# Second attention of a vision tower: paired heads in row halves, division moved to the contexts

## Chip, cores and metric

The kernel runs on the eight cores of one Trainium2 chip. Each core does two of sixteen images and talks to no other. The metric is device time in microseconds of the slowest core.

## The reference, cut to what matters

A vision tower with 65 tokens of width 192 an image: patch embedding, a first attention, a four-layer block with attention and experts ("layer 0" to "layer 3" below), a second attention, and a last block of experts. The change is in the second attention, 12 heads of width 16. Every image's 65 tokens are queries; the keys and values are these 65 and 196 more rows made from `sc_token`, the same for all images, so a query has 261 keys.

```
x = _layernorm(h)                                    # (16, 65, 192)
xt = concatenate([x, broadcast(sc_token)], axis=1)   # (16, 261, 192)
q, k, v = (xt @ W_qkv) split in 12 heads of 16
attn = softmax(q @ k^T * 16 ** -0.5, axis=-1)
out = (attn @ v) heads joined, first 65 rows
h = h + out @ W_proj + b_proj
```

All numbers are 32-bit floats.

## The kernel before

Everything is written by hand: five queues (`block.sync`, `block.gpsimd`, `block.scalar`, `block.vector`, `block.tensor`), each in its own order, tied by semaphores. SyncE only streams weights. Tokens lie along the free axis: `xc` and `uT` are [128, 2, 130], 130 being two images of N = 65.

**Layout.** Heads are padded to HP = 32 partitions, four in a group of 128 (HG = 4), in NG = 3 groups. `qz` holds for every group and image four blocks of 65 queries; block x has the queries of head x in its own 32 partitions and zeros in the others. So a matmul of a block (the stationary side) against `kcat[:, g, i, :]` (128 partitions, 261 keys streamed) gives one head's scores, [65, 261]. PSUM is eight banks of 512 columns, `bank[:, b]`.

**Units.** A unit is two heads of one image, BU = 12 in all. `divmod(u, HB)` gives image and pair; unit u's scores lie in banks 2 (u % 3) and the next, so AHEAD = 3 units may be under way. Its steps:

1. TensorE, `b_scores`: two matmuls of 261 columns.
2. VectorE, `largest`: one maximum over both banks (L1122). Where the norm was not folded into the queries (`undivided(u)`, the blocks that ScalarE copied) a product with it follows (L1126).
3. ScalarE, `exps`: two exponentials into `bP` (L800), each with its sum read back by an accumulator read.
4. VectorE: reciprocal of the sums (L1133). GpSimdE: product of the probabilities with it, 65x522 (L607).
5. TensorE, `b_transposed`: six transposes of 65 rows into bank 6 (L1656), for the last three units into a score bank.
6. ScalarE: eviction of the 98x390 result to `bPT` (L809).
7. TensorE, `b_values`: three matmuls, 64 weight columns (the values of both heads), 130 streamed; of the 64 by 130 result each head needs its own quarter. ScalarE (L817) and VectorE (L1151) copy one head each to `yT`.

TensorE's loop is scores of u + 3, transposes of u, values of u - 1. Ahead of it stand the key, query and value projections of the 65 tokens; ScalarE copies two of the four query blocks (L679), VectorE scales the other two (L1110). Behind it `back` projects `yT` (six matmuls of 130 columns), VectorE adds the residual (L1154), and `ln_mean(3)` starts the last block. `keep_warm(n, b)` issues n matmuls whose result nobody reads. TensorE's matmuls are all recorded at L1194 (the helper `mm`), its transposes at L1656 here and L1400 in the layers; a 32-bit matmul leaves two records, a transpose one.

**Tiles elsewhere.** The layers' attention already uses 64-row operands in alternating halves (`values1`, "64*65") and 64-column weights ("128*64"); the first attention uses 32-column weights ("65*32"). `power_of` (L622, L624) makes an inverse from Ln and Exp; the first attention and the layers divide their contexts with it.

Of the kernel before, what the change touches and what calls it, by code (L numbers as in the profile page):

```python
# [25 lines left out]
N = NP + 1  # L26
# [5 lines left out]
HP = 32  # L32
# [108 lines left out]
def vit_tower(nc, a, out):  # L141
    ctx = ExitStack()
    with ctx:
# [105 lines left out]
        yT = qT[:, NG:2 * NG, :]  # L249
        vz = v[:, :, 0:HEADS * HP].rearrange("p i (h d) -> p i h d", h=HEADS)  # L250
# [90 lines left out]
        b_inv = sem("b_inv")  # L341
        b_nrm, b_nrmd = sem("b_nrm"), sem("b_nrmd")
        b_pt = sem("b_pt")
        b_pa = sem("b_pa")
        b_y = sem("b_y")
        b_ya, b_yd = sem("b_ya"), sem("b_yd")
# [22 lines left out]
        DVE_UNITS = (BU - 1,)  # L369
# [38 lines left out]
        def unit_and_sums(u):  # L408
            i, s = divmod(u, HB)
            return bP[:, i, 2 * s:2 * s + 2, 0:KEYS], sm[:, i, 2 * s:2 * s + 2].unsqueeze(2).broadcast_to([N, 2, KEYS])  # L410

        def undivided(u):

            return 2 * (u % HB) % HG < 2
# [5 lines left out]
        def own_head(u, x):  # L420

            i, s = divmod(u, HB)
            h = 2 * s + x
            r = slice(h % HG * HP, (h % HG + 1) * HP)
            return yT[r, h // HG, i * N:(i + 1) * N], bank[r, 7, x * N:(x + 1) * N]
# [99 lines left out]
        def _(pool):  # L525
# [89 lines left out]
        def _(act):  # L615
# [59 lines left out]
            def own_blocks(a0, a1, src, signal):  # L675

                for h in range(a0, a1):
# [104 lines left out]
            act.wait_ge(c_mem, 6)  # L782
# [6 lines left out]
            own_blocks(0, 2, bank[:, 3], b_qa)  # L789

            act.wait_ge(b_qkv, 3)
            act.activation(rq[:, :], bank[0:N, 6, 0:IMAGES], ACT.Copy, scale=DH ** -0.5).then_inc(b_rq, 1)
            act.wait_ge(b_rq, 1)

            def exps(u):
                i, s = divmod(u, HB)
                act.wait_ge(b_mx, u + 1)
                for k in range(2):
                    h = 2 * s + k
                    last = act.activation(bP[:, i, h, 0:KEYS], bank[0:N, 2 * (u % AHEAD) + k, 0:KEYS], ACT.Exp,  # L800
                                          scale=rq[:, i:i + 1] if undivided(u) else 1.0, bias=mx[:, i, h:h + 1], accum_out=sm[:, i, h:h + 1])
                last.then_inc(b_ex, 1)

            for u in range(AHEAD):
                exps(u)
            for u in range(BU + 1):
                if u < BU:
                    act.wait_ge(b_pt, u + 1)
                    act.activation(bPT[:, u % 2].rearrange("p t n -> p (t n)"), bank[0:SCH, transposed_bank(u), 0:KT * 2 * N],  # L809
                                   ACT.Copy).then_inc(b_pa, 1)  # L810
                if u + AHEAD < BU:
                    exps(u + AHEAD)

                if u >= 1:
                    act.wait_ge(b_y, u)
                    dst, src = own_head(u - 1, 0)
                    act.activation(dst, src, ACT.Copy).then_inc(b_ya, 1)  # L817
# [22 lines left out]
        def _(dve):  # L840
# [248 lines left out]
            dve.wait_ge(c_mem, 6)  # L1089
# [18 lines left out]
            for h in range(2, HG):  # L1108
                r = slice(h * HP, (h + 1) * HP)
                dve.scalar_tensor_tensor(qz[r, :, :, h * N:(h + 1) * N],  # L1110
                                         bank[r, 3, 0:NG * T].rearrange("p (g i n) -> p g i n", g=NG, i=IMAGES), DH ** -0.5,
                                         by_token(slice(h * HP, (h + 1) * HP)), ALU.mult, ALU.mult).then_inc(b_qd, 1)
            dve.wait_ge(b_qkv, 3)
            dve.tensor_copy(vp[:, :, :, 0:DH], bank[0:N, 5, 0:IMAGES * D].rearrange("p (i h d) -> p i h d", i=IMAGES, h=HEADS)
                            ).then_inc(b_vd, 1)

            def largest(u):
                i, s = divmod(u, HB)
                dve.wait_ge(b_s, u + 1)
                b0 = 2 * (u % AHEAD)  # L1120
                m = mx[:, i, 2 * s:2 * s + 2]
# [7 lines left out]
            def inverse(u):  # L1129
                i, s = divmod(u, HB)  # L1130
                dve.wait_ge(b_ex, u + 1)
                x = sm[:, i, 2 * s:2 * s + 2]
                dve.reciprocal(x, x).then_inc(b_inv, 1)  # L1133
                if u in DVE_UNITS:
                    dve.wait_ge(b_inv, u + 1)
                    p, x = unit_and_sums(u)
                    dve.tensor_tensor(p, p, x, ALU.mult).then_inc(b_nrmd, 1)

            for u in range(AHEAD):
                largest(u)  # L1140
                if u:
                    inverse(u - 1)
            for u in range(BU + 1):
                if u + AHEAD < BU:
                    largest(u + AHEAD)
                if u + AHEAD - 1 < BU:
                    inverse(u + AHEAD - 1)

                if u >= 1:
                    dve.wait_ge(b_y, u)  # L1150
                    dve.tensor_copy(*own_head(u - 1, 1)).then_inc(b_yd, 1)  # L1151
# [40 lines left out]
        def _(pe):  # L1192
# [126 lines left out]
            def values(b, w):  # L1319

                for i in range(IMAGES):
# [301 lines left out]
            keys_and_queries(4, wk, 3, loaded(pe, "b_q"), xc, 2, (b_qkv, b_qkv))  # L1623
            wait(pe, l_done, 2, 1)

            for i in range(IMAGES):
                mm(bank[0:N, 6, i:i + 1], ln_rstd[:, i * N:(i + 1) * N], ident[:, 0:1], True, True)
            pe.wait_ge(b_scd, 1)
            values(5, wv).then_inc(b_qkv, 1)

            def b_scores(u):
                i, s = divmod(u, HB)
                if u >= AHEAD:
                    pe.wait_ge(b_ex, u - AHEAD + 1)
                for k in range(2):
                    h = 2 * s + k
                    g, x = divmod(h, HG)
                    last = mm(bank[0:N, 2 * (u % AHEAD) + k, 0:KEYS], qz[:, g, i, x * N:(x + 1) * N], kcat[:, g, i, :], True, True)
                last.then_inc(b_s, 1)

            def b_transposed(u):
                i, s = divmod(u, HB)
                if 0 < u < BU - AHEAD:

                    pe.wait_ge(b_pa, u)
                if u > BU - AHEAD:

                    keep_warm(1, 6)
                if u in DVE_UNITS:
                    pe.wait_ge(b_nrmd, DVE_UNITS.index(u) + 1)  # L1650
                else:
                    pe.wait_ge(b_nrm, u + 1 - sum(k < u for k in DVE_UNITS))
                for t in range(KT):
                    for x in range(2):
                        k = (2 * t + x) * N
                        last = pe.transpose(bank[0:SCH, transposed_bank(u), k:k + N], bP[:, i, 2 * s + x, t * SCH:(t + 1) * SCH], ident[0:N, 0:N])  # L1656
                last.then_inc(b_pt, 1)

            def b_values(u):

                i, s = divmod(u, HB)
                pe.wait_ge(b_pa, u + 1)
                if u >= 2:
                    pe.wait_ge(b_ya, u - 1)
                    pe.wait_ge(b_yd, u - 1)
                half = s % 2 * D1
# [200 lines left out]
```

## Time and profile before

| | |
|---|---|
| median of 3 runs | 288.55 us (288.47 to 290.25) |
| the profiled execution | 290.32 us |
| its span, slowest core (0) | 288.6 us |
| spans of the eight cores | 281.7 to 288.6 us |
| mean granted TensorE clock | 0.976 (core 0) to 1.000 (core 1) |
| second attention, first scores to projection's end, core 0 | 234.66 to 265.87 us |

The profiled execution's time is 1.7 us above its span (what lies before the first and behind the last instruction). The granted clock is a share of 2.4 GHz: 0.50 is 1.2 GHz. All rows below are of core 0. Starts and durations of TensorE's rows overlap: the time a group takes in the queue is the distance from its start to the next group's start; the duration also holds the end of the pipeline.

### The profile page before, as it was taken

Reading aid. Unit: us, or ns where it says so; the run is one execution under the profiler, and the core shown is the slowest. Engines: PE = TensorE matmul, PEld = TensorE weight load, DVE = VectorE, ACT = ScalarE, POOL = GpSimd, SP = SyncE. Lnnn points to the kernel's source line nnn. Section 1 sums busy time; section 2 is a strip of 40 time slices with the busy share of each in tenths; the row PEclk is TensorE's granted clock in tenths of the full one; section 3 lists DMA queues with packets and bytes.
Section 4 is the critical chain, followed back from the end, with each engine's and each line's share of the span. In section 5 each row is a group of like instructions: output and inputs, shape, how many; then the busy total and the mean of one; then the engine's idle time right before and its main releaser. Section 6 shows DMA issues by size and latency. Waiting matters only on the chain.

```text
span 288.6 us, 7462 instructions; the slowest of 8 cores (281.7 to 288.6 us)
## 1 busy us (share of the span) xinstructions
PE 268.0 (93%) x2766; PEld 228.9 (79%) x2766; DVE 107.2 (37%) x287; ACT 105.2 (36%) x289; POOL 62.3 (22%) x81
## 2 busy tenths in 40 slices
PE   7799998999899999999899989999999888999985
PEld 7787974887498999987489748899999755778974
DVE  2235237432745212212843363531210355452341
ACT  2234035422534222402542253333221448782350
POOL 6100114021410323300402040023315106450000
PEclk9999997999999999999999977999999999999989
DMA  6956999999836497884328620525800000000000
GB/s 160 289 171 153 244 262 216 296 335 331 288 81 224 99 257 249 268 264 162 119 81 276 238 95 37 166 55 100 295 0 2 0 1 3 0 2 0 2 3 14
DMA packets 29442, 42.14 MB, mean 146 GB/s; under 512 B 13824, under 2 KB 21632, under 8 KB 29408
## 3 DMA queue, kind: packets, MB, share of 16 engines
q1 hardware_dynamic: 29264, 41.47, 48.5%
q8 instruction: 23, 0.38, 0.6%
q10 hardware_dynamic: 144, 0.20, 0.2%
q14 instruction: 11, 0.09, 0.1%
HBM read 41.56 MB, written 0.10 MB: 144 GB/s over the span
## 4 chain that ended last, share of the span: by engine, by line
PE 82%; DVE 5%; issue 4%; ACT 3%; DMA 3%; POOL 1%; SPq 0%; DVEq 0%; ACTq 0%; POOLq 0%
PE bank L1194 77%; DMA ring<-in_weights 3%; PE bank L1400 2%; DVE big L969 2%; PE bank L1656 1%; POOL big L574 1%; DVE mx L976 1%; ACT qT L726 1%; ACT big L717 1%; ACT big L800 1%; DVE mx L1122 0%; DVE kz L1110 0%; ACT big L689 0%; DVE xn L888 0%; ACT rstd L622 0%
## 5 line engine op out<-in xcount | busy, mean ns | idle before, releaser
L1194 PE MATMUL bank<-big,ring 128*128 128x130 f32 (+1 forms) x644 | 67.5, 284 | 0.4 <-DVE big L1184 0.3
L1194 PEld LDWEIGHTS bank<-big,ring 128*128 128x128 f32 (+1 forms) x644 | 61.3, 173 | 5.3 <-issue 3.3
L1194 PE MATMUL bank<-xn,ring 128*128 128x130 f32 (+1 forms) x384 | 35.7, 279 | 0.8 <-DVE xn L888 0.8
L1194 PEld LDWEIGHTS bank<-xn,ring 128*128 128x128 f32 (+1 forms) x384 | 33.6, 189 | 2.1 <-issue 1.1
L593 POOL TENSOR_TENSOR big<-big 128x390 f32<-128x390 f32 x16 | 17.6, 1117 | 64.9 <-ACT big L763 33.4
L1194 PE MATMUL bank<-ug,ring 128*128 128x130 f32 (+1 forms) x288 | 28.9, 282 | 0.5 <-DVE ug L962 0.5
L1076 DVE TENSOR_TENSOR big<-big 128x390 f32<-128x390 f32 x16 | 12.1, 768 | 42.2 <-ACT big L773 35.4
L1194 PEld LDWEIGHTS bank<-ug,ring 128*128 128x128 f32 (+1 forms) x288 | 25.8, 189 | 2.5 <-issue 1.5
L773 ACT ACTIVATE big<-bank 128x390 f32<-128x390 f32 x32 | 13.7, 502 | 34.9 <-PE bank L1194 34.9
L1194 PE MATMUL bank<-big,v 128*64 128x65 f32 (+3 forms) x312 | 21.0, 246 | 0.1
L1194 PE MATMUL bank<-mean_of 128*128 128x128 f32 x122 | 18.7, 305 | 1.9 <-DVE mean_half L850 1.6
L1194 PEld LDWEIGHTS bank<-big,v 128*64 128x64 f32 (+3 forms) x312 | 18.3, 144 | 2.5 <-issue 0.4
L555 POOL TENSOR_SCALAR ug_next<-uT,vec 128x130 f32<-128x130 f32 x14 | 8.4, 615 | 51.8 <-DVE ug L962 45.7
L574 POOL TENSOR_TENSOR big<-big,mx 65x390 f32<-65x390 f32 x16 | 13.3, 834 | 28.9 <-DVE mx L976 28.9
L1194 PE MATMUL bank<-ring,ug 128*65 128x384 f32 (+1 forms) x64 | 19.4, 541 | 0.0
L1194 PEld LDWEIGHTS bank<-mean_of 128*128 128x128 f32 x122 | 16.8, 215 | 2.7 <-issue 2.5
L1400 PEld LDWEIGHTS bank<-cst,big 65*65 65x65 f32 x96 | 7.8, 154 | 12.0 <-issue 11.7
L607 POOL TENSOR_TENSOR big<-big,sm 65x522 f32<-65x522 f32 x11 | 11.6, 1055 | 22.9 <-DVE sm L1133 22.9
L717 ACT ACTIVATE big<-big 65x390 f32<-65x390 f32 x16 | 8.4, 525 | 20.8 <-POOL big L574 20.8
L701 ACT ACTIVATE sq<-uT 128x130 f32<-128x130 f32 x16 | 4.8, 311 | 28.9 <-DVE uT L952 28.5
L1400 PE MATMUL bank<-cst,big 65*65 65x65 f32 x96 | 9.9, 246 | 5.3 <-ACT big L717 5.3
L1194 PE MATMUL bank<-big,kz 128*65 128x261 f32 x48 | 12.6, 392 | 1.3 <-ACT big L800 0.9
(183 smaller groups left out, 349.1 us busy)
## 6 DMA issues: line engine op xcount, KB each, us to landing
ring<-in_weights SPq DMA_DIRECT2D x51, 576.0 KB, 7.0
ring<-in_weights SPq DMA_DIRECT2D x19, 384.0 KB, 5.4
ring<-in_weights SPq DMA_DIRECT2D x4, 128.0 KB, 3.9
ring<-in_weights SPq DMA_DIRECT2D x1, 480.0 KB, 6.7
ring<-in_weights SPq DMA_DIRECT2D x10, 48.0 KB, 3.1
ring<-in_weights SPq DMA_DIRECT2D x7, 64.0 KB, 3.5
ring<-in_weights SPq DMA_DIRECT2D x1, 292.0 KB, 2.6
ring<-in_weights SPq DMA_DIRECT2D x3, 96.0 KB, 2.4
```

Of the source, the lines that this page charges most:

```text
L555: pool.tensor_scalar(ug_next[:, c, :], uT[:, c, :], vecs(gain, 2 * layer + c), None, ALU.mult).then_inc(n_next.sem, 1)
L574: return pool.tensor_tensor(p, p, x[:, i, h * HB:(h + 1) * HB].unsqueeze(2).broadcast_to([N, HB, N]), op)
L593: pool.tensor_tensor(x, x, over(cwb[:, e, :], FH), ALU.mult).then_inc(e_mulp.sem, 1)
L607: pool.tensor_tensor(p, p, x, ALU.mult).then_inc(b_nrm, 1)
L701: act.activation(sq[:, c, :], uT[:, c, :], ACT.Square).then_inc(n_sq.sem, 1)
L717: act.activation(P[:, h, i, :], P[:, h, i, :], ACT.Exp).then_inc(p_exp.sem, 1)
L726: act.activation(qT[:, h * FH:(h + 1) * FH, :], chunks(bank[:, h], FH), ACT.Copy).then_inc(q_ev.sem, 1)
L773: act.activation(hid[:, slot(e), s * FH:(s + 1) * FH, :], chunks(bank[:, (0, 4)[e % 2] + s], FH), ACT.Gelu).then_inc(e_act.sem, 1)
L969: dve.scalar_tensor_tensor(P[:, h, i, :], bank[0:N, u, 0:HB * N], rcol[:, i:i + 1], bias[:, h * HB:(h + 1) * HB, :].rearrange("p h k -> p ...
L1076: dve.tensor_tensor(x, x, over(cwb[:, e, :], FH), ALU.mult).then_inc(e_muld.sem, 1)
L1194: return pe.matmul(dst, lhs, rhs, start=start, stop=stop)
L1400: last = pe.transpose(bank[0:N, u, k * N:(k + 1) * N], P[:, h, i, k * N:(k + 1) * N], ident[0:N, 0:N])
```

## The change

Eight edits, all in the second attention:

1. **Pairs.** A unit is heads k and k + 2 of a group, which lie in partitions 0 to 63 and 64 to 127. `PAIRS` lists them: image 0 first all k = 0, then all k = 1; image 1 group by group. Each score matmul uses its 64 partitions alone.
2. **Values.** Each head has its own 32 weight columns, and its context lands in its own 32 partitions of bank 7, all three groups and both images side by side (6 x 65 columns). Six matmuls of 65 columns a unit.
3. **Division at the contexts.** Column 16 of every head's values is 1, so row 16 of a context is the sum of the probabilities. The accumulator reads, L1133 and L607 are gone. VectorE copies the raw contexts (`raw`), TensorE spreads row 16 over the head's partitions with `pick` (`b_totals`), ScalarE forms Ln and Exp to `bR` (`inverse`), GpSimdE multiplies. For the last two units the sums are made from `bPT` by matmuls with ones (`b_sums`), and VectorE multiplies straight from PSUM.
4. **Evictions.** ScalarE evicts the transposes of even units, VectorE those of odd ones.
5. **First units.** The first scores wait for ScalarE's query blocks and the keys; VectorE's are waited for later. The value projection of image 1 stands behind the first three scores, then `keep_warm(2, 6)`, then the first transposes.
6. **Banks.** Queries are projected to bank 6, the norm's column to 3, values to 7.
7. **Projection.** It accumulates group by group; only the last third waits for the last two units. The `keep_warm` ahead of it and those ahead of the last two transposes are gone.
8. **GpSimdE** writes the ones of the values and builds `pick` (from `ug_next`), both ahead of the stage.

```
-        DVE_UNITS = (BU - 1,)
+        PAIRS = [(0, g, k) for k in range(2) for g in range(NG)] + [(1, g, k) for g in range(NG) for k in range(2)]
...
         def undivided(u):
-            return 2 * (u % HB) % HG < 2
+            return PAIRS[u][2] == 0
...
+        def heads_of(u):
+            i, g, k = PAIRS[u]
+            return [(g * HG + x, slice(x * HP, (x + 1) * HP)) for x in (k, k + 2)]
+
+        def context(i, g0=0, g1=NG):
+            return yT[:, g0:g1, i * N:(i + 1) * N], bank[:, 7, (i * NG + g0) * N:(i * NG + g1) * N].rearrange("p (g n) -> p g n", g=g1 - g0)
+
+        NORMED = ((0, 0, NG), (1, 0, NG - 1), (1, NG - 1, NG))
+        R_BANKS = (6, 1, 3)
...
+            pool.wait_ge(c_mem, 6)
+            pool.memset(v[:, :, 0:2 * HEADS * HP].rearrange("p i (h d) -> p i h d", d=HP)[:, :, :, DH:DH + 1], 1.0).then_inc(c_mem, 1)
             wait(pool, y_0, OUTS[f"f{LAYERS - 1}"], 1)
             pool.memset(bP[:, :, :, KEYS:], 0.0)
-            for u in range(BU):
-                if u in DVE_UNITS:
-                    continue
-                pool.wait_ge(b_inv, u + 1)
-                p, x = unit_and_sums(u)
-                pool.tensor_tensor(p, p, x, ALU.mult).then_inc(b_nrm, 1)
+            pool.tensor_copy(pick.rearrange("p (x c) -> p x c", x=HG), ident[:, DH::HP].unsqueeze(2).broadcast_to([128, HG, HP])).then_inc(c_mem, 1)
+            for k in range(2):
+                i, g0, g1 = NORMED[k]
+                pool.wait_ge(b_inv, k + 1)
+                pool.wait_ge(b_raw, k + 1)
+                y, _ = context(i, g0, g1)
+                pool.tensor_tensor(y, y, bR[:, g0:g1, i * N:(i + 1) * N], ALU.mult).then_inc(b_nrm, 1)
...
-            own_blocks(0, 2, bank[:, 3], b_qa)
+            own_blocks((0, 2), bank[:, 6], b_qa)
...
+            def inverse(k):
+                i, g0, g1 = NORMED[k]
+                act.wait_ge(b_sum, k + 1)
+                power_of(bR[:, g0:g1, i * N:(i + 1) * N], bank[:, R_BANKS[k], 0:(g1 - g0) * N].rearrange("p (g n) -> p g n", g=g1 - g0), -1.0, 0.0, 1.0, b_inv)
...
+            exps(0)
+            for u in range(0, BU, 2):
+                exps(u + 1)
+                if u == BU - 2:
+                    inverse(0)
+                act.wait_ge(b_pt, u + 1)
+                act.activation(bPT[:, 0].rearrange("p t n -> p (t n)"), bank[0:SCH, transposed_bank(u), 0:KT * 2 * N],
+                               ACT.Copy).then_inc(b_pa, 1)
+                if u + 2 < BU:
+                    exps(u + 2)
+            inverse(1)
+            inverse(2)
...
+            def raw(k):
+                dve.wait_ge(b_y, (HB, 2 * HB - 2)[k])
+                dve.tensor_copy(*context(*NORMED[k])).then_inc(b_raw, 1)
             for u in range(AHEAD):
                 largest(u)
+            dve.wait_ge(b_qkv, 4)
+            dve.tensor_copy(vp[:, :, :, 0:DH], bank[0:N, 7, 0:IMAGES * D].rearrange("p (i h d) -> p i h d", i=IMAGES, h=HEADS)
+                            ).then_inc(b_vd, 1)
+            for u in range(BU):
+                if u + AHEAD < BU and not u % 2:
+                    largest(u + AHEAD)
+                if u % 2:
+                    if u == BU - 1:
+                        raw(1)
+                    dve.wait_ge(b_pt, u + 1)
+                    dve.tensor_copy(bPT[:, 1].rearrange("p t n -> p (t n)"), bank[0:SCH, transposed_bank(u), 0:KT * 2 * N]).then_inc(b_pd, 1)
+                    if u + AHEAD < BU:
+                        largest(u + AHEAD)
+                if u == HB:
+                    raw(0)
+            dve.wait_ge(b_y, BU)
+            dve.wait_ge(b_inv, 3)
+            dve.tensor_tensor(y, x, bR[:, g0:g1, i * N:(i + 1) * N], ALU.mult).then_inc(b_end, 1)
...
             def b_scores(u):
+                for j in range(2):
+                    r, x = slice(j * D1, (j + 1) * D1), k + 2 * j
+                    last = mm(bank[0:N, 2 * (u % AHEAD) + j, 0:KEYS], qz[r, g, i, x * N:(x + 1) * N], kcat[r, g, i, :], True, True)
...
             def b_values(u):
+                rows_evicted(u)
+                if u == HB:
+                    pe.wait_ge(b_raw, 1)
+                at = (i * NG + g) * N
+                for t in range(KT):
+                    rows, terms = probabilities(u, t)
+                    for h, r, p in terms:
+                        last = mm(bank[r, 7, at:at + N], vsp[:, t, h, :] if t < 2 else vz[0:N, i, h, :], p, t == 0, t == KT - 1)
+                last.then_inc(b_y, 1)
...
+            for u in range(AHEAD):
+                if u == 1:
+                    pe.wait_ge(b_rq, 1)
+                b_scores(u)
+            values(7, wv, (1,)).then_inc(b_qkv, 1)
             pe.wait_ge(b_qd, 2)
+            keep_warm(2, 6)
+            b_transposed(0)
             for u in range(BU + 1):
                 if u + AHEAD < BU:
                     b_scores(u + AHEAD)
+                if u == 1:
+                    pe.wait_ge(b_vd, 1)
+                if 0 < u < BU:
                     b_transposed(u)
+                if u == BU - 1:
+                    b_totals(1)
+                if u >= BU - 1:
+                    last = b_sums(u - 1)
+                    if u == BU:
+                        last.then_inc(b_sum, 1)
                 if u >= 1:
                     b_values(u - 1)
+                if u == BU - AHEAD:
+                    b_totals(0)
             w = loaded(pe, "b_o")
-            keep_warm(3, 4)
+            pe.wait_ge(b_nrm, 2)
+            for k in range(NG):
+                if k == NG - 1:
+                    pe.wait_ge(b_end, 1)
+                for c in range(2):
+                    at = (2 * k + c) * D0
+                    last = mm(bank[:, c, 0:T], w[:, at:at + D0], yT[:, k, :], k == 0, k == NG - 1)
+                    if k == NG - 1:
+                        last.then_inc(y[c].sem, 1)
```

## Rows read from the trace of the kernel before

**Rows 1.** The page: the chain that ended last, shares of the span by engine.
```profile
PE 82%; DVE 5%; issue 4%; ACT 3%; DMA 3%; POOL 1%; SPq 0%; DVEq 0%; ACTq 0%; POOLq 0%
```

**Rows 2.** By stage: length; busy of PE, PEld, DVE, ACT, POOL; granted clock; DMA.
```profile
234.00:240.00 6.00, 4.29 (x21) 2.23 (x20) 3.93 (x10) 2.47 (x10) 1.12 (x2) 1.00 0.00 0
240.00:258.00 18.00, 17.59 (x134) 12.77 (x132) 9.21 (x29) 14.91 (x53) 9.42 (x9) 1.00 0.01 2
```

**Rows 3.** Timeline of the start: us, duration, engine, line, operation, count, idle before.
```profile
232.63 1.00 ACT L679 ACTIVATE kz<-bank 32x390 f32<-32x390 f32 x2 [0.80 <-PE bank L1194]
...
233.20 1.16 DVE L1110 SCALAR_TENSOR_TENSOR kz<-bank,ln_rstd 32x390 f32<-32x390 f32 x2
...
234.66 2.83 PE L1194 MATMUL bank<-big,kz 128*65 128x261 f32 x12 [0.42 <-DVE kz L1110]
235.83 0.70 DVE L1122 TENSOR_REDUCE mx<-bank 65x2 f32<-65x522 f32 x1 [0.89 <-PE bank L1194]
236.70 0.23 DVE L1126 TENSOR_SCALAR mx<-mx,rq 65x2 f32<-65x2 f32 x1 [0.18 <-DVE mx L1122]
...
238.64 1.05 POOL L607 TENSOR_TENSOR big<-big,sm 65x522 f32<-65x522 f32 x1 [13.98 <-DVE sm L1133]
...
239.84 0.52 PE L1656 MATMUL bank<-cst,big 65*98 65x65 f32 x6 [0.40 <-POOL big L607]
```

**Rows 4.** Timeline of one step of the loop, TensorE alone.
```profile
242.91 1.09 PE L1194 MATMUL bank<-big,kz 128*65 128x261 f32 x4
243.84 0.51 PE L1656 MATMUL bank<-cst,big 65*98 65x65 f32 x6
244.28 0.88 PE L1194 MATMUL bank<-big,v 98*64 98x130 f32 x6
245.09 1.09 PE L1194 MATMUL bank<-big,kz 128*65 128x261 f32 x4
```

**Rows 5.** Timeline of the tail, TensorE alone.
```profile
258.16 0.55 PE L1656 MATMUL bank<-cst,big 65*98 65x65 f32 x6
...
264.36 1.51 PE L1194 MATMUL bank<-qT,ring 128*128 128x130 f32 x12
```

**Rows 6.** Timeline, tiled matmuls of the first attention and of layer 1.
```profile
26.04 0.54 PE L1194 MATMUL bank<-big,v 65*32 65x65 f32 x24
...
26.50 0.94 PE L1194 MATMUL bank<-mean_of 128*128 128x128 f32 x6
...
75.88 1.51 PE L1194 MATMUL bank<-ring,ug 64*65 64x384 f32 x8
77.32 0.57 PE L1400 MATMUL bank<-cst,big 65*65 65x65 f32 x6
...
78.20 0.52 PE L1194 MATMUL bank<-big,v 128*64 128x65 f32 x12
78.65 0.57 PE L1400 MATMUL bank<-cst,big 65*65 65x65 f32 x6
```

**Rows 7.** Second attention's groups by form (busy, mean ns); then layer 1's timeline.
```profile
L800 ACT ACTIVATE big<-bank,mx,rq 65x261 f32<-65x261 f32 x12 | 6.7, 559 | 4.3 <-DVE mx L1126 4.3
...
L809 ACT ACTIVATE big<-bank 98x390 f32<-98x390 f32 x12 | 5.9, 494 | 3.0 <-PE bank L1656 2.9
...
77.99 0.56 DVE L1014 COPY big<-bank 65x390 f32<-65x390 f32 x1 [0.48 <-PE bank L1400]
...
78.83 0.33 ACT L622 ACTIVATE big<-bank 128x195 f32<-128x195 f32 x1
```

**Rows 8.** Layer 3: stretches of 1 us as in Rows 2; then the timeline.
```profile
168.00:169.00 1.00, 0.53 (x8) 0.49 (x9) 0.90 (x2) 0.33 (x2) 0.83 (x1) 1.00 0.00 0
170.00:171.00 1.00, 1.00 (x6) 0.22 (x3) 0.58 (x2) 0.95 (x3) 0.09 (x1) 0.50 0.00 0
176.00:177.00 1.00, 1.00 (x18) 0.97 (x16) 0.36 (x1) 0.40 (x2) 0.00 (x0) 0.63 0.03 8
...
173.14 0.92 PE L1400 MATMUL bank<-cst,big 65*65 65x65 f32 x6
```

More of the change, by code:

```diff
@@ L673, in ln_block, with own_blocks @@
                 inverse_root(ln_rstd[:, :], bank[:, 7, 0:T], eps5, l_rs)
-            def own_blocks(a0, a1, src, signal):
-                for h in range(a0, a1):
+            def own_blocks(heads, src, signal):
+                for h in heads:
                     r = slice(h * HP, (h + 1) * HP)
@@ L797, in exps @@
                 act.wait_ge(b_mx, u + 1)
                 for k in range(2):
-                    h = 2 * s + k
-                    last = act.activation(bP[:, i, h, 0:KEYS], bank[0:N, 2 * (u % AHEAD) + k, 0:KEYS], ACT.Exp,
-                                          scale=rq[:, i:i + 1] if undivided(u) else 1.0, bias=mx[:, i, h:h + 1], accum_out=sm[:, i, h:h + 1])
+                    last = act.activation(bP[:, i, s + k, 0:KEYS], bank[0:N, 2 * (u % AHEAD) + k, 0:KEYS], ACT.Exp,
+                                          scale=rq[:, i:i + 1] if undivided(u) else 1.0, bias=mx[:, i, s + k:s + k + 1])
@@ L1317, in keys_and_queries, with values @@
                 last_q.then_inc(signals[1], 1)
-            def values(b, w):
-                for i in range(IMAGES):
+            def values(b, w, images=range(IMAGES)):
+                for i in images:
                     dst, n = bank[0:N, b, i * D:(i + 1) * D], slice(i * N, (i + 1) * N)
@@ L1655, in b_transposed, with probabilities @@
                         k = (2 * t + x) * N
-                        last = pe.transpose(bank[0:SCH, transposed_bank(u), k:k + N], bP[:, i, 2 * s + x, t * SCH:(t + 1) * SCH], ident[0:N, 0:N])
+                        last = pe.transpose(bank[0:SCH, transposed_bank(u), k:k + N], bP[:, i, s + x, t * SCH:(t + 1) * SCH], ident[0:N, 0:N])
                 last.then_inc(b_pt, 1)
-            def b_values(u):
[L1661 to L1666, printed above, removed]
-                f, f1 = s * D1, n + s * D1
-                dst = bank[half:half + D1, 7, 0:2 * N]
-                for j in range(2):
-                    mm(dst, v[0:SCH, j, f1:f1 + D1], bPT[:, u % 2, j, :], j == 0, False)
-                mm(dst, v[0:N, i, f:f + D1], bPT[0:N, u % 2, 2, :], False, True).then_inc(b_y, 1)
+            def probabilities(u, t):
+                rows = SCH if t < 2 else N
+                return rows, [(h, r, bPT[0:rows, u % 2, t, j * N:(j + 1) * N]) for j, (h, r) in enumerate(heads_of(u))]
@@ new lines, in b_sums @@
+            def b_sums(u):
+                rows_evicted(u)
+                for t in range(KT):
+                    rows, terms = probabilities(u, t)
+                    for h, r, p in terms:
+                        last = mm(bank[r, R_BANKS[2], 0:N], ones[0:rows, 0:HP], p, t == 0, t == KT - 1)
+                return last
+            def b_values(u):
+                i, g, _ = PAIRS[u]
+                rows_evicted(u)
+                if u == HB:
+                    pe.wait_ge(b_raw, 1)
+                at = (i * NG + g) * N
+                for t in range(KT):
+                    rows, terms = probabilities(u, t)
+                    for h, r, p in terms:
+                        last = mm(bank[r, 7, at:at + N], vsp[:, t, h, :] if t < 2 else vz[0:N, i, h, :], p, t == 0, t == KT - 1)
+                last.then_inc(b_y, 1)
```

112 lines of the change are left out of this document (32 added, 80 removed).

## The prediction

> **What bounds the kernel now.** The page's chain of work comes first: TensorE holds 82% of the span [rows 1], so time is won where TensorE's queue gets shorter or waits less. The second attention is read next, in the table by stage: from 240 to 258 us TensorE is busy 17.59 of 18.00 us, ScalarE 14.91, VectorE 9.21, GpSimdE 9.42, at a granted clock of 1.00, and from 234 to 240 us, before the loop is filled, only 4.29 of 6.00 [rows 2]. So this stage has two parts with different limits: a start bound by latency, and a loop bound by TensorE.
>
> The start, in order of time [rows 3]: the first scores begin at 234.66, 0.30 behind VectorE's two query blocks (233.20 + 1.16 = 234.36); the first maximum starts 1.17 later, its product with the norm ends at 236.93, the exponentials run to 238.2, GpSimdE divides from 238.64 to 239.69, and the first transposes start at 239.84. One step of the loop [rows 4]: scores start at 242.91, transposes at 243.84, values at 244.28, the next scores at 245.09. So 0.93 + 0.44 + 0.81 = 2.18 us for two heads, with no gap on TensorE. The tail [rows 5]: the first unit without new scores is transposed at 258.16, the projection starts at 264.36 and ends at 264.36 + 1.51 = 265.87.
>
> **The change: what one unit costs TensorE.** The loop's rows [rows 4] fit four cycles of the granted 2.4 GHz for each streamed column, 1.67 ns: two scores of 261 columns make 0.87, and 0.93 is seen; three values of 130 columns make 0.65, and 0.81 is seen, 0.16 more, which I take for leaving the 64-column tiles.
>
> Scores in row halves: the pair of heads now sits in partitions 0 to 63 and 64 to 127 and writes two banks. Layer 1 shows such matmuls [rows 6]: four of 64 rows and 384 columns, alternating halves, last from 75.88 to the next start at 77.32, 1.44 us. One after the other they would take 2.56; two at a time 1.28, so 0.16 is left for leaving the tiled shape. For 261 columns: 261 x 4 / 2.4 = 0.44, plus 0.16 = 0.60 (0.93 before). Values with 32-column weights: six matmuls of 65 columns, two at a time. Six of 64-column tiles last 0.45 (78.20 to 78.65) [rows 6], that is 3 x 0.108 = 0.33 and 0.12 for leaving; twelve of 32-column tiles last 0.46 with four at a time (26.04 to 26.50) [rows 6], 0.33 plus 0.13. I take 0.33 + 0.16 = 0.49 (0.81 before). Transposes: 0.44 from start to start; a group of six lasts 0.51 to the end of its pipeline behind whole-array work [rows 4] and 0.57 behind tiled work [rows 6]; here they stand behind tiled scores, so 0.44 to 0.50, and I take 0.47. Sum 0.60 + 0.47 + 0.49 = 1.56 us a unit instead of 2.18. The bounds: 0.44 + 0.44 + 0.33 and 0.05 a shape change below (1.3), both pairs in series above (0.87 + 0.16 + 0.47 + 0.65 + 0.16 = 2.31).
>
> The Trainium skill (TensorEngine Tiling, Key Properties) says that changing the tiling mode, not just the tile, drains TensorE. The rows agree with 0.12 to 0.16 for leaving a tiled shape. The unit goes from two shapes to three; were a full 0.16 also paid on leaving the transposes, where I pay 0.03, the end would be 1.4 us later, 281.7.
>
> **Do the other engines keep up with 1.56?** VectorE for two units: two maxima of 0.70, one unit's wait and product 0.41 (0.17 + 0.24), one eviction of a 98x390 tile, a 65x390 copy is 0.56 [rows 7]: 2.4, or 1.2 a unit. ScalarE for two units: two exponentials with a norm at 0.56, two without, taken no longer, one eviction at 0.49 [rows 7]: at most 2.7, 1.4 a unit; it loses the accumulator reads, one head copy a unit and half the evictions. GpSimdE's 1.05 a unit leaves the loop. The transposes share bank 6: unit u+1 can only start when u is evicted, 0.17 + 0.56 + 0.25 = 0.98 behind u's end, and values and scores between fill 0.49 + 0.60 = 1.09. A slack of 0.1: TensorE stays the bound, narrowly. So the fewer ScalarE and VectorE instructions are worth nothing by themselves.
>
> **The walk through the queues.** Latencies from [rows 3]: scores' last issue to VectorE 0.24 (1.17 - 0.93), VectorE to ScalarE 0.1, an engine to TensorE 0.15 to 0.30; I take 0.22 behind ScalarE, 0.25 behind VectorE.
>
> Start. The first scores need ScalarE's two query blocks (heads 0 and 2 of each group) and not VectorE's: 232.63 + 1.00 + 0.22 = 233.85 (234.66 before). Only one image's value projection stands ahead. First maximum 233.85 + 0.60 + 0.24 = 234.69; VectorE is free at 234.36, so its query blocks hide under the scores. With 0.70 + 0.17 + 0.24 the maximum is ready at 235.80, the exponentials run from 235.89 to 236.91 (2 x 0.56 - 0.1), and the transposes start 0.22 later at 237.13, since the reciprocal and the 1.05 of GpSimdE are gone. The second value projection (0.67) and two warming matmuls (0.43) end at 236.75 and hide there; without that gap they would cost 1.1. Instead of 239.84: **2.7 us gained**, 1.1 by the earlier maximum, 1.6 by the missing division.
>
> Loop to unit 9's transposes, the first without new scores. Queue: nine transposes, nine scores, eight values, 9 x 0.47 + 9 x 0.60 + 8 x 0.49 = 13.55, none of them waiting by the sums above: 237.13 to 250.68. Before 239.84 to 258.16, 18.32: **4.8 us gained**.
>
> Tail. Unit 9 0.47 and values 0.49 to 251.64; the sums' broadcast of image 0 (195 columns, 0.33 + 0.1) to 252.07; transposes 10, values 9, transposes 11 to 253.50. The second broadcast needs VectorE's raw copy of ten units' contexts (0.25 and about 0.3, half a [rows 7] copy) and TensorE's wake (0.25): 253.81. Broadcast 0.32, sums 0.38, values 0.49, sums 0.38 to 255.38, values to 255.87. The first two thirds of the projection need GpSimdE's product: Ln 0.33 [rows 7], an Exp of the same tile taken alike, 0.45 and 0.34 with the handover between, and about 0.5 on GpSimdE (1.05 for 522 elements a partition) are done by 255.9, four matmuls of 0.22 end at 256.8. The last third hangs on Ln, Exp and VectorE's product behind the sums of unit 11, about 1.6 us behind 255.38: 257.0; two matmuls and the pipeline: 257.59. From 250.68 that is 6.9, before 258.16 to 265.87 7.7: **0.8 us gained**. Work added there (two broadcasts, two sums, 1.5 us) eats most of what shorter units save; the head copies and three groups of warming matmuls go. The two residual additions now come together and not one behind the other matmul group: 0.1 lost, an estimate from [rows 5]: there the second follows a matmul group of 0.7.
>
> GpSimdE's new memset and copy (48 and 128 elements a partition) lie in its idle time before 226 us and cost nothing; in the stage's path they would cost a few tenths. No DMA is added or moved. Behind the stage nothing changes.
>
> Sum: 2.7 + 4.8 + 0.8 - 0.1 = **8.2 us**. The profiled execution took 290.32 with a span of 288.6, 1.77 above the median, equal to the slowest timed run; I carry the difference over: 290.3 - 8.2 = 282.1, and from the median **280.3 us**.
>
> **The rivals.**
> *Eviction or drain binds.* The slack at bank 6 is 0.1 us. If the 98-partition eviction takes 0.7 and each handover 0.08 more, the walk ends 1.6 later, 281.9; with 0.33 for leaving a tiled shape (a drain twice that of the rows) 3.6 later, 283.9. For it: three engines meet in each unit. Against: the rows.
> *One kind of pair runs in series*, for instance since the value pairs write one bank: scores in series add 4.8 (285.1), values 4.2 (284.5). Against: layers and first attention pair in the same way and overlap [rows 6].
> *Both in series, the change doing nothing of what it says for TensorE*: 2.31 a unit, and the walk ends 0.7 behind the old end, 289.3.
> *The clock falls* (the slower side). In layer 3 the granted clock went to 0.50, 1.2 GHz, behind a stretch in which TensorE was busy about half of the time, stayed there into the stretch from 176 to 177 (0.63), and the six transposes took 0.92 [rows 8]. At that clock a unit costs 0.87 + 0.16 + 0.79 + 0.65 + 0.16 = 2.63 (streams doubled; transposes 0.92 less the pipeline's end), more than the old unit at full clock; each such unit takes back 1.07, so from 7.7 of 12 units (20 us) at the low clock the kernel is slower, and with all twelve it takes 293. One fall as long as that one, up to 7 us, costs 1.07 / 2.63 of its length, up to 2.9: 281.9 for 4 us, 283.2 for 7. For it: shorter matmuls. Against: the stretch 234 to 240, less busy than the new start, kept 1.00 [rows 2].
>
> **How the numbers follow.** Forecast (278 to 281.5) 0.62; eviction or drain (281.5 to 284) 0.13; one fall 0.09; one kind in series 0.07; both in series 0.05; low clock throughout 0.04. Below: with 0.05 for a shape change the walk ends 2.0 earlier, 278.3, and the last evictions could be hidden better: 278. Above, to leave no more than 2 in 10 out, 285.2, which takes in the rivals up to one kind in series. A measurement of this kernel tells about 1% (2.9 us) from no change: faster 0.90, same 0.05 (both in series), slower 0.05.
>
> **What will show it.** Scores of consecutive units 1.5 to 1.6 apart; the pair of score matmuls starting almost together; first transposes 2.7 earlier against the end of the block before; TensorE with no wait in the loop, ScalarE and VectorE each waiting once per two units; stage end 8.2 earlier. I am wrong if TensorE waits on the evictions, if pairs start 0.4 apart, or if PEclk shows low tenths here.

## The result, and the profile after

The changed kernel took 280.11 us (median of 4, 278.84 to 281.33), the kernel before 289.35 (288.47 to 290.25) beside it: ratio 0.968, 95% interval 0.961 to 0.975, faster. The forecast was 280.3 (278.0 to 285.2). The profiled execution took 279.23 us with a span of 277.4 (core 0 again; all cores 272.4 to 277.4, before 281.7 to 288.6). Executions in which the cores of a die showed a lower granted clock and took clearly longer than the others are left out of every median and ratio here.

The chain of the page, to lay beside [rows 1]: TensorE still holds it.
```profile
PE 81%; issue 4%; ACT 4%; DVE 4%; DMA 3%; POOL 1%; SPq 0%; DVEq 0%; ACTq 0%; POOLq 0%
```
The stage in three stretches, core 0, columns as in [rows 2]: start, loop, tail. In the loop TensorE has no idle time at all, from 239.51 to 248.71 every step takes 1.53, and the granted clock is 1.00 throughout.
```profile
230.00:236.40 6.40, 5.85 (x51) 4.36 (x51) 4.15 (x9) 3.01 (x8) 0.00 (x0) 1.00 0.00 1
236.40:249.60 13.20, 13.20 (x186) 8.35 (x186) 9.34 (x20) 9.33 (x23) 0.00 (x0) 1.00 0.01 3
249.60:256.20 6.60, 6.28 (x113) 5.48 (x109) 2.20 (x6) 3.93 (x12) 0.95 (x2) 1.00 0.01 2
```
The start, core 0, to lay beside [rows 3]: first scores, their maximum, the second value projection, the exponentials, the first transposes.
```profile
233.26 1.54 PE L1199 MATMUL bank<-big,kz 64*65 64x261 f32 x12 [0.20 <-ACT kz L683]
234.02 0.70 DVE L1124 TENSOR_REDUCE mx<-bank 65x2 f32<-65x522 f32 x1 [0.19 <-PE bank L1199]
...
234.73 0.86 PE L1199 MATMUL bank<-ring,uT 128*65 128x192 f32 x4
...
235.22 2.02 ACT L803 ACTIVATE big<-bank,mx,rq 65x261 f32<-65x261 f32 x4 [1.91 <-DVE mx L1128]
...
236.38 0.52 PE L1657 MATMUL bank<-cst,big 65*98 65x65 f32 x6 [0.35 <-ACT big L803]
```
One step of the loop, TensorE alone, to lay beside [rows 4]: 0.59 + 0.47 + 0.47 = 1.53 us a unit.
```profile
246.59 0.66 PE L1199 MATMUL bank<-big,kz 64*65 64x261 f32 x4
247.18 0.55 PE L1657 MATMUL bank<-cst,big 65*98 65x65 f32 x6
247.65 0.54 PE L1199 MATMUL bank<-big,v 98*32 98x65 f32 x12
248.12 0.66 PE L1199 MATMUL bank<-big,kz 64*65 64x261 f32 x4
```
The tail, to lay beside [rows 5]: unit 9's transposes; the sums of unit 10 (behind them the values of unit 10 and the sums of unit 11 run interleaved); the values of unit 11; GpSimdE's last product; the projection; VectorE's product for its last third.
```profile
249.65 0.55 PE L1657 MATMUL bank<-cst,big 65*98 65x65 f32 x6
...
252.95 0.54 PE L1199 MATMUL bank<-big,ones 98*32 98x65 f32 x12
...
253.82 0.51 PE L1199 MATMUL bank<-big,v 98*32 98x65 f32 x12
254.01 0.42 POOL L611 TENSOR_TENSOR qT<-qT 128x130 f32<-128x130 f32 x1 [1.10 <-ACT qT L628]
...
254.57 1.58 PE L1199 MATMUL bank<-qT,ring 128*128 128x130 f32 x12 [0.24 <-POOL qT L611]
254.77 0.22 DVE L1156 TENSOR_TENSOR qT<-bank,qT 128x65 f32<-128x65 f32 x1 [1.62 <-ACT qT L628]
```

To compare kernels whose work ahead of the stage ran differently, I count stage times from the same matmul, the norm's second moment just ahead of the stage (core 0: 230.35 before, 229.83 after), to the projection's end. On the eight cores of one kernel this agrees within 0.02 us where nothing else is said.

| us, core 0 | before | after | gained | predicted |
|---|---|---|---|---|
| to the first scores | 4.31 | 3.43 | 0.88 | 0.81 |
| to the first transposes | 9.49 | 6.55 | 2.94 | 2.7 |
| from there to unit 9's transposes | 18.32 | 13.27 | 5.05 | 4.8 |
| from there to the projection's end | 7.71 | 6.50 | 1.21 | 0.8 |
| stage | 35.52 | 26.32 | 9.2 | 8.3 without the additions |

The span of core 0 fell by 11.2: 0.5 ahead of the stage, 9.2 in it, and 1.5 behind it, where 1.2 lie in the last block, at another clock. The end of the last block, before and then after (columns as in [rows 2]):
```profile
277.00:288.60 11.60, 8.20 (x78) 7.12 (x78) 2.76 (x7) 1.79 (x4) 0.00 (x0) 0.85 0.04 10
```
```profile
267.00:277.40 10.40, 6.68 (x78) 5.72 (x78) 2.76 (x7) 2.12 (x5) 0.00 (x0) 1.00 0.04 11
```
The same 78 matmul records, 1.2 us shorter. Which cores meet such a fall differs from run to run, so medians of one kernel wander by about 1 us, and the experiments are read by their stage times.

### The profile page after: what moved, and what is told of

It is laid out like the page before. It is cut to its first block, busy times and chain, and to the rows that moved or that the text cites. A ratio compares the mean times of both kernels' runs of the same rounds, so it can differ in the third digit from the quotient of the medians.

```text
span 277.4 us, 7544 instructions; the slowest of 8 cores (272.4 to 277.4 us)
## 1 busy us (share of the span) xinstructions
PE 258.3 (93%) x2860; PEld 220.5 (79%) x2860; DVE 105.7 (38%) x271; ACT 99.0 (36%) x253; POOL 52.3 (19%) x74
## 4 chain that ended last, share of the span: by engine, by line
PE 81%; issue 4%; ACT 4%; DVE 4%; DMA 3%; POOL 1%; SPq 0%; DVEq 0%; ACTq 0%; POOLq 0%
PE bank L1199 76%; DMA ring<-in_weights 3%; PE bank L1405 3%; PE bank L1657 2%; DVE big L975 2%; POOL big L575 1%; DVE mx L982 1%; ACT qT L730 1%; ACT big L721 1%; ACT big L839 1%; ACT big L803 0%; ACT big L693 0%; DVE xn L894 0%; ACT kz L683 0%; ACT rstd L626 0%
## 5 line engine op out<-in xcount | busy, mean ns | idle before, releaser
L1199 PE MATMUL bank<-big,ring 128*128 128x130 f32 (+1 forms) x644 | 65.9, 280 | 0.4 <-DVE big L1189 0.3
L1199 PEld LDWEIGHTS bank<-big,ring 128*128 128x128 f32 (+1 forms) x644 | 59.8, 170 | 5.2 <-issue 3.1
L1199 PE MATMUL bank<-mean_of 128*128 128x128 f32 x116 | 17.0, 299 | 1.9 <-DVE mean_half L856 1.6
L1199 PEld LDWEIGHTS bank<-mean_of 128*128 128x128 f32 x116 | 15.6, 211 | 2.1 <-issue 1.9
L1199 PE MATMUL bank<-big,v 128*64 128x65 f32 (+2 forms) x384 | 16.8, 230 | 0.0
L1199 PEld LDWEIGHTS bank<-big,v 128*64 128x64 f32 (+2 forms) x384 | 15.1, 132 | 1.9
L975 DVE SCALAR_TENSOR_TENSOR big<-bank,rcol,bias 65x390 f32<-65x390 f32 x16 | 9.8, 612 | 8.2 <-PE bank L1199 8.2
L1199 PE MATMUL bank<-big,ones 128*64 128x195 f32 (+3 forms) x104 | 11.9, 341 | 0.2
```

The costliest lines, as they stand in the source:

```text
L975: dve.scalar_tensor_tensor(P[:, h, i, :], bank[0:N, u, 0:HB * N], rcol[:, i:i + 1], bias[:, h * HB:(h + 1) * HB, :].rearrange("p h k -> p ...
L1199: return pe.matmul(dst, lhs, rhs, start=start, stop=stop)
```

## The experiments

Each starts from the changed kernel and changes what its diff shows. "Stage" is against its 26.32 us.

| | stage | median us | ratio to before, run beside it (95%) |
|---|---|---|---|
| e1, scores on whole rows | +3.21 | 283.08 | 0.984 (0.980 to 0.988) |
| e2, values head by head | +1.35 | 280.0 | 0.973 (0.969 to 0.976) |
| e3, old start | +0.72 | 279.09 | 0.969 (0.965 to 0.972) |
| e4, product in each unit | +5.55 to +5.70 | 285.75 | 0.992 (0.988 to 0.995) |
| e5, ScalarE evicts alone | +0.09 | 279.83 (2 runs) | 0.966 (0.961 to 0.972) |
| e6, with accumulator reads | +0.34 | 278.58 (2 runs) | 0.962 (0.957 to 0.967) |
| e7, four value tiles at once | -0.73 to -0.62 | 277.86 | 0.960 (0.957 to 0.963) |
| e8, no warming matmuls | 0.00 | 279.62 | 0.966 (0.958 to 0.974) |
| e9, e4 with TensorE kept busy | +3.21 to +3.25 | 281.01 (one run) | |
| e10, e7 with an earlier copy | -0.65 to -0.54 | 279.08 | 0.964 (0.958 to 0.970) |
| e11, the changed kernel again | 0.00 | 279.69 | 0.968 (0.963 to 0.973) |

**Are the pairs what shortens a unit?** e1 streams all 128 rows for each score, so the two halves can't run side by side:
```
-                    r, x = slice(j * D1, (j + 1) * D1), k + 2 * j
+                    r, x = slice(0, 128), k + 2 * j
```


> Only the score matmuls change back to all 128 partitions (the other rows of the query block are zeros). Theory A, TensorE's queue sets the loop and the two scores of a unit run side by side in row halves: a pair costs 0.93 again instead of 0.59, the transposes 0.44 instead of 0.475, the loop's unit 1.84 instead of 1.53, and with the start the stage is 3.4 us longer, some 283.5. Theory B, the loop gained because ScalarE, VectorE and GpSimdE were relieved: under 1 us longer.

Two steps of its loop, core 1: scores take 0.93 again, transposes behind them 0.44, values still 0.47.
```profile
238.63 1.09 PE L1199 MATMUL bank<-big,kz 128*65 128x261 f32 x4
239.56 0.51 PE L1657 MATMUL bank<-cst,big 65*98 65x65 f32 x6
240.00 0.54 PE L1199 MATMUL bank<-big,v 98*32 98x65 f32 x12
240.47 1.09 PE L1199 MATMUL bank<-big,kz 128*65 128x261 f32 x4
```
So row halves save 0.34 a unit, and the transposes pay 0.03 for standing behind a tiled shape. Of the 3.21 lost, 0.64 lie in the start and 2.57 in the loop.

What the shapes cost can be read here too. The Trainium skill (TensorEngine Tiling (Array Packing), Key Properties) says that changing the tiling mode drains TensorE. The rows agree, but each change has its own price. The full 0.16 that the prediction weighed for leaving the transposes is not there: they take 0.475 in the changed kernel and 0.44 here and in the kernel before. Leaving a tiled shape costs 0.155 behind scores (0.59 for a stream of 0.435) and 0.145 behind values (0.47 for one of 0.325). Entering one is not free either. In e1's start, core 1, scores on whole rows follow the transposes, which then take 0.34 from start to start, 0.10 less than where tiled values follow (read from rows alone, no run isolates it):
```profile
235.63 0.51 PE L1657 MATMUL bank<-cst,big 65*98 65x65 f32 x6
235.97 1.93 PE L1199 MATMUL bank<-big,kz 128*65 128x261 f32 x8
```
The kernel before paid this 0.10 as well, in its 0.44 ahead of 64-column values; so the third shape adds only the 0.03.

e2 issues one head's three values and then the other's:
```
-                for t in range(KT):
-                    rows, terms = probabilities(u, t)
-                    for h, r, p in terms:
+                for j in range(2):
+                    for t in range(KT):
+                        rows, terms = probabilities(u, t)
+                        h, r, p = terms[j]
```


> The six value matmuls of a unit are issued head by head (three into one column tile, then three into the other) and not in turn. If matmuls run side by side only with the neighbour in the queue, one of the three pairs is left: 5 x 0.108 + 0.13 = 0.67 instead of 0.47, 2.7 us longer over the stage, some 282.8. Rival, TensorE finds the partner further down the queue: no change within 0.3 us of stage.

Its values take 0.61 (core 0):
```profile
240.01 0.67 PE L1199 MATMUL bank<-big,v 98*32 98x65 f32 x12
240.62 0.66 PE L1199 MATMUL bank<-big,kz 64*65 64x261 f32 x4
```
Both expectations missed: 0.61 less 0.145 for leaving is some four streams of 0.108 in a row, where all pairs would be three and none six. The order matters, and two pairs still run side by side. The single records of this group show which. A head's third matmul has 65 rows, the others 98, and each matmul leaves two records. The first head's third starts at 240.27, behind six records of 98 rows (240.02 to 240.24), though only four of them are the first head's. So the second head's first matmul, whose first record starts at 240.16, ran beside the first head's second (240.15) and ahead of a matmul that stands before it in the queue; its third (240.41) ran alone, as the first head's first did.

**What is the start worth?** e3 projects both images' values first and waits for VectorE's query blocks, as before:
```
-            values(7, wv, (0,))
+            values(7, wv).then_inc(b_qkv, 1)
...
+            pe.wait_ge(b_qd, 2)
             for u in range(AHEAD):
...
-            values(7, wv, (1,)).then_inc(b_qkv, 1)
-            pe.wait_ge(b_qd, 2)
```


> The first scores wait for VectorE's query blocks again and both value projections stand ahead of them; nothing else. Theory A: the first scores start 0.9 later, so do the first transposes, and the loop and tail are unchanged: stage 0.9 longer. Rival, the start is hidden behind something else (the maxima of the second and third unit): under 0.3 longer.

First scores 4.15 instead of 3.43 from the start of the count, first transposes 7.27 instead of 6.56, and nothing is given back later: 0.72 of the 0.9 expected.

**What is the missing division worth?** e4 puts a product of 65x522 by ones on GpSimdE back between each unit's exponentials and its transposes; it changes no value:
```
+            for u in range(BU):
+                i, s = u // HB, 2 * (u % HB)
+                pool.wait_ge(b_ex, u + 1)
+                p = bP[:, i, s:s + 2, 0:KEYS]
+                pool.tensor_tensor(p, p, ones[0:N, 0:2].unsqueeze(2).broadcast_to([N, 2, KEYS]), ALU.mult).then_inc(b_one, 1)
...
-                pe.wait_ge(b_ex, u + 1)
+                pe.wait_ge(b_one, u + 1)
```


> GpSimdE multiplies each unit's probabilities (65x522, 1.05 us) again, here by ones, ahead of the transposes; reciprocal and accumulator reads stay away. Theory A: the start is 1.2 us longer, in the loop the product hides behind 1.53 of TensorE, and the tail pays about 0.9 once: 2 us in all, stage 2.1 longer. Rival, the division's removal is what carries the gain: a loop unit becomes longer than 1.6 and the stage 4 us or more longer.

The start lost 1.20, as expected. The loop lost 1.02, and there I expected nothing: steps alternate between 1.50 and 1.86. Its rows on core 1: the transposes of one unit, ScalarE's eviction of them, its next exponentials, GpSimdE's products and the transposes that wait for them; then the last such wait.
```profile
247.01 0.52 PE L1663 MATMUL bank<-cst,big 65*98 65x65 f32 x6 [0.26 <-POOL big L611]
...
247.62 0.50 ACT L824 ACTIVATE big<-bank 98x390 f32<-98x390 f32 x1 [1.23 <-PE bank L1663]
...
248.01 1.02 ACT L809 ACTIVATE big<-bank,mx,rq 65x261 f32<-65x261 f32 x2
...
249.17 2.07 POOL L611 TENSOR_TENSOR big<-big,ones 65x522 f32<-65x522 f32 x2 [1.29 <-ACT big L809]
...
250.37 0.52 PE L1663 MATMUL bank<-cst,big 65*98 65x65 f32 x6 [0.26 <-POOL big L611]
...
253.73 0.52 PE L1663 MATMUL bank<-cst,big 65*98 65x65 f32 x6 [0.83 <-POOL big L611]
```
The exponentials end at 249.03, the product at 250.2, the transposes start at 250.37. ScalarE evicts every second unit and only then forms the exponentials of the unit two further on. So this chain, from one unit's transposes (247.01) to those of the unit two further on (250.37), takes 3.36, and two steps of 1.53 no longer hold it. By the expectation's own terms the rival held: the mean step is 1.68 and the stage 5.6 longer, though not all of this is the product's own. Whether another order of ScalarE's queue would hide the product wasn't tried. In the tail a wait of 0.83 follows, and then the clock falls. Three stretches of core 1, columns as in [rows 2]:
```profile
253.00:254.00 1.00, 0.27 (x5) 0.30 (x6) 0.00 (x0) 0.72 (x3) 1.00 (x2) 1.00 0.00 0
...
255.00:256.00 1.00, 1.00 (x9) 0.65 (x9) 0.69 (x2) 0.00 (x0) 0.10 (x1) 0.65 0.00 0
256.00:257.00 1.00, 1.00 (x25) 1.00 (x28) 0.00 (x0) 0.59 (x2) 0.00 (x0) 0.50 0.06 16
```
On this core TensorE was busy 0.27 of one microsecond, 0.97 of the next, and then the granted clock went to 0.50. It went to 0.50 in the tail of all eight cores, and the projection took 2.97 instead of 1.58 on six of them (2.38 and 2.67 on the others). e9 tells the product and the clock apart: e4 with four `keep_warm` matmuls in the gaps of the tail.
```
+                    if u > BU - AHEAD:
+                        keep_warm((3, 1)[u - BU + AHEAD - 1], 1)
                     b_transposed(u)
```


> As e4, with three warming matmuls ahead of the transposes of unit 10 and one ahead of unit 11's, in the gaps where TensorE waits for GpSimdE. Theory: 1.4 or more of e4's 5.6 us was the clock, which fell to 0.50 there on every core because TensorE stood idle; with the gaps filled the granted clock stays 1.00, the projection takes 1.58 instead of 2.97, and the stage is 1.3 to 2 us shorter than e4's. Rival, the clock falls whatever stands in the gaps: the stage is as long as e4's or longer by the four matmuls.

The stretch from 250 to 262 in e4 and then in e9, core 1 of each:
```profile
250.00:262.00 12.00, 10.85 (x131) 9.38 (x130) 4.04 (x9) 4.31 (x12) 4.22 (x6) 0.72 0.01 1
```
```profile
250.00:262.00 12.00, 11.70 (x154) 10.88 (x153) 2.92 (x12) 4.31 (x16) 2.10 (x4) 1.00 0.01 3
```
With the clock held at 1.00 on all cores the stage is 29.53 to 29.57. So the product costs 3.2 by itself (1.20 start, 1.02 loop, 1.0 tail), and the fall that it brings about another 2.4. e9 was executed once, with the same picture on all eight cores.

**Does sharing the evictions or dropping the reads matter?** e5 lets ScalarE evict every unit, e6 puts the accumulator reads back:
```
-            for u in range(0, BU, 2):
-                exps(u + 1)
+            for u in range(BU):
+                if u + 1 < BU:
+                    exps(u + 1)
...
-                act.activation(bPT[:, 0].rearrange("p t n -> p (t n)"), bank[0:SCH, transposed_bank(u), 0:KT * 2 * N],
+                act.activation(bPT[:, u % 2].rearrange("p t n -> p (t n)"), bank[0:SCH, transposed_bank(u), 0:KT * 2 * N],
...
-                    dve.tensor_copy(bPT[:, 1].rearrange("p t n -> p (t n)"), bank[0:SCH, transposed_bank(u), 0:KT * 2 * N]).then_inc(b_pd, 1)
```


> ScalarE evicts the transposes of all units, VectorE none; else as changed. ScalarE then has about 1.06 + 0.25 = 1.3 us a unit against TensorE's 1.53. Theory A, TensorE's queue is the bound and the sharing is worth nothing by itself: stage within 0.5 us. Rival, ScalarE's copy now stands behind two exponentials for every unit, bank 6 comes free late, and TensorE waits: 1 to 3 us longer, steps above 1.6.

```
-                                          scale=rq[:, i:i + 1] if undivided(u) else 1.0, bias=mx[:, i, s + k:s + k + 1])
+                                          scale=rq[:, i:i + 1] if undivided(u) else 1.0, bias=mx[:, i, s + k:s + k + 1], accum_out=sm[:, i, s + k:s + k + 1])
```


> Each exponential also reads its sum back again (0.19 us of ScalarE each), nobody uses it; 1.06 + 0.4 = about 1.5 us of ScalarE a unit. Theory A: 0.2 at the start and no wait in the loop, stage under 0.6 longer. Rival, the loop has no slack on ScalarE: steps of 1.6 and more, 1.5 us or more longer.

In e5's loop ScalarE is busy 11.30 of 13.20 us instead of 9.33, and TensorE still all of it (core 4; columns as in [rows 2]):
```profile
236.40:249.60 13.20, 13.20 (x186) 8.35 (x186) 8.25 (x16) 11.30 (x27) 0.00 (x0) 1.00 0.01 3
```
e6 lost 0.19 in the start, 0.10 in the first step and 0.05 in the tail, nothing in the loop's other steps.

**How near is the next bound?** e7 runs the values of both units of a group in all four 32-column tiles at once, every second step:
```
                 for t in range(KT):
-                    rows, terms = probabilities(u, t)
-                    for h, r, p in terms:
+                    for v_ in (u, u + 1):
+                        rows, terms = probabilities(v_, t)
+                        for h, r, p in terms:
...
-            for u in range(BU + 1):
+            for u in range(BU):
```
with four buffers for the evicted transposes, both images' units in groups of two (k = 0, then k = 1), and the orders of ScalarE, VectorE and the tail to fit.

> Values of two units (k = 0 and k = 1 of a group, both images ordered so) are issued together, so that four 32-column tiles are busy at once; probabilities get four buffers. TensorE's own sum falls from 1.53 to 1.3 a unit. If TensorE's queue alone is the bound: steps average 1.3, stage 2 us or more shorter. Theory A with its narrow slack: transposes share bank 6, eviction and handover take 0.98 behind 0.475 of transposes, so the step cannot fall below 1.455: stage 0.3 to 1.0 shorter, with TensorE waiting 0.4 in every second step.

Core 5, TensorE and the two evictions of bank 6:
```profile
239.02 0.55 PE L1657 MATMUL bank<-cst,big 65*98 65x65 f32 x6
239.50 0.66 PE L1199 MATMUL bank<-big,kz 64*65 64x261 f32 x4
...
239.66 0.50 ACT L819 ACTIVATE bPT<-bank 98x390 f32<-98x390 f32 x1 [0.77 <-PE bank L1657]
...
240.41 0.52 PE L1657 MATMUL bank<-cst,big 65*98 65x65 f32 x6 [0.26 <-ACT bPT L819]
240.86 0.55 PE L1199 MATMUL bank<-bPT,v 98*32 98x65 f32 x24
...
241.04 0.56 DVE L1143 COPY bPT<-bank 98x390 f32<-98x390 f32 x1 [0.74 <-PE bank L1657]
...
241.34 0.66 PE L1199 MATMUL bank<-big,kz 64*65 64x261 f32 x4
241.93 0.55 PE L1657 MATMUL bank<-cst,big 65*98 65x65 f32 x6
```
Twelve value matmuls take 0.48, as long as six did. TensorE's own work falls to some 1.3 a unit, the mean step only to 1.455, and two different bounds make this mean. The step from 240.41 to 241.93 is full of TensorE's own work, 0.45 + 0.48 + 0.59 = 1.52. In the step from 239.02 to 240.41 there are no values, and the transposes wait for ScalarE's eviction of bank 6: it ends at 240.16, they start 0.25 later, 1.39 in all. So bank 6 allows 1.39 behind ScalarE's eviction, 0.14 below the changed kernel's 1.53. Behind VectorE's, which takes 0.06 more, it would be 1.45 with the same 0.25, an estimate. That the mean equals the 0.475 + 0.98 of the expectation is chance. e10, with VectorE's copy of the raw contexts one maximum earlier, was meant to shorten e7's tail:

> As e7, and VectorE copies image 0's raw contexts ahead of the maximum of unit 10 instead of behind it, since e7's trace has TensorE waiting 0.20 for that copy. If that wait is all: the stage is 0.1 to 0.2 shorter than e7's 25.6. Rival, the maximum comes 0.25 later and so do exponentials and transposes of unit 10: no change or 0.1 longer.

It missed, and its rival held: the stage is 25.67 to 25.78 where e7's is 25.59 to 25.70, about 0.1 longer. Splitting each eviction between two engines, which aims at the wait for bank 6, wasn't tried.

**Controls.** e8 leaves out `keep_warm(2, 6)`; e11 is the changed kernel unaltered, beside e10.

> The two warming matmuls ahead of the first transposes are left out. Theory A: they lie in a gap, nothing changes (stage within 0.05). Rival, the clock: without them the granted clock falls in the stage and the loop's steps go to 2.6 for some microseconds, 1.6 to 3 us longer.

> The changed kernel itself, on the same chip as e10, to measure e10 against it. Stage 26.32 on every core again; device time 0.4 to 0.9 us above e10's if the stage alone decides, else the cores' clock behind the stage blurs it.

Both have the stage of the changed kernel to 0.01 us at clock 1.00; the two matmuls of e8 filled a gap that cost nothing. e10's median lies 0.6 below e11's on the same chip, as its stage does (0.54 to 0.65).

## Why the prediction was right, and where it was off

**Unit.** 1.56 predicted, 1.53 measured, each part within 0.02. e1 shows the score pairing. The value pairing is read from the rows, 0.47 where the kernel before had 0.81, and e2 shows that it hangs on the order; no run puts the old 64-column values back.

**Start.** First scores 0.88 against 0.81, first transposes 2.94 against 2.7. Two exponentials behind each other took 1.16 to TensorE's start (235.22 to 236.38), not 1.24, and the first maximum started 0.76 behind the first scores, not 0.84. Of the 2.94, e3 accounts for 0.72, e4 for 1.20, e1 for 0.64 (its first scores are whole-row again) and e6 for 0.19. That makes 2.75; the remaining 0.2, the reciprocal among it, wasn't taken apart.

**Loop.** 5.05 against 4.8, no wait on TensorE, as forecast. The slack of 0.1 at bank 6 is borne out: it is 0.14 behind ScalarE's eviction by e7. Behind VectorE's this row of core 0 ends at 248.39, the next transposes start at 248.71, and with a handover of 0.25, as behind ScalarE's in e7, 0.07 are left, an estimate.
```profile
247.83 0.56 DVE L1147 COPY big<-bank 98x390 f32<-98x390 f32 x1 [0.62 <-PE bank L1657]
```
The rival of a binding eviction fell.

**The step that failed: the division.** The prediction paid 1.6 us for its removal, all in the start, and said of the loop that GpSimdE's 1.05 "leaves the loop" without a price. The start's price holds: e4 has 1.20 for the product there, e6 0.19 for the reads. But by e9 the product alone is worth 3.2, and 2.0 of it lie in loop and tail: with units of 1.53 and this order of ScalarE's queue it would have bound every second step. The forecast did not suffer because the sum by TensorE's queue holds once the product is gone; but the price belongs to each reason differently than I gave it. With the product still in each unit the loop would have gained 4.0 instead of 5.05, and the stage 3.6 (35.5 to 31.9, e4, with its clock) instead of 9.2.

**The clock rival** was given a stage of half-busy TensorE; in the changed kernel 1.00 held on all cores. But it is close: behind the gaps of e4's tail, the longest 0.83, the clock fell, at a cost of 2.4 us.

**Tail: mis-sized.** 1.21 against 0.8. I put sums and values one behind the other, 1.74; the values of unit 10 and the sums of unit 11 write different column tiles and overlapped, and all four groups ran from 252.95 to 254.33 with the pipeline's end. And the projection's last third, which I let wait, did not: VectorE's product ended at 254.99. Instead its first third waited 0.24 for GpSimdE.

**Residual additions.** Projection's end to the norm's mean of the sum went from 0.61 to 0.65: 0.04 lost, 0.1 predicted.

**The number was partly luck.** The stage gained 9.2 against a sum of 8.2: 0.24 more in the start, 0.25 in the loop, 0.4 in the tail, 0.06 in the additions. The forecast took 8.2 from the 288.55 of three runs; with a fourth the median before was 289.35, 0.8 higher. The two errors nearly cancel, which is why 280.3 lies so near 280.11.

**Median.** The stage gained 9.2 and the medians differ by 9.2, which wander by about 1 themselves; the profiled execution gained 11.1, since there the clock behind the stage (1.5) and 0.5 ahead of it came on top.

## What to carry to other kernels

Halving one engine's part of a pipeline step is worth its full price only if the chain of the others fits the shorter step: price each removed operation at the new step, not at the old one, where the bound engine still hid it. Put matmuls that own different tiles next to each other in the queue, in pairs or fours. Where the mean step equals a bound, check that every step does: e7's 1.455 is the mean of 1.52 and 1.39. Look at the gaps of a short tail for the clock as well as for the time: four matmuls that nobody reads were worth 2.4 us in e9.

## What the runs showed of the hardware that I had not expected

- Six matmuls of 65 columns in two 32-column tiles and twelve in four take the same time, 0.47 and 0.48 us, and matmuls that accumulate into different banks and column tiles (the values of one unit, the sums of the next) overlap in the same way.
- Leaving a tiled shape costs 0.145 to 0.155 us; the transposes behind one pay 0.03. Entering one costs as well: six transposes take 0.34 us ahead of whole-array scores (e1's start) and 0.44 ahead of tiled values.
- The order in the queue counts, but not by neighbours alone: six value matmuls head by head take 0.61 us, some four streams, where pairwise order makes three. In e2's records the fourth matmul of the queue starts at 240.16, ahead of the third at 240.27.
- One wait of 0.83 us in a tail of small matmuls was followed by a clock of 0.50 on all eight cores, while the start of the kernel before, busy 4.29 of 6.00 us, had kept 1.00 [rows 2].
